# A four-layer graph network: the batch-norm stage's first linear layer kept in SBUF between its two uses

**Profile.** The page is one execution under the profiler, slowest core; times in us unless marked ns, Lnnn a source line. Parts: engine busy times, 40 slices in busy tenths (PEclk is TensorE's granted clock), DMA queues, the critical chain, the costliest instruction groups (busy, mean ns, idle before and its releaser), DMA issues.

```text
span 1502.7 us, 25237 instructions
## 1 busy us (share of the span) xinstructions
PE 1303.8 (87%) x7971; PEld 937.3 (62%) x7971; DVE 1004.8 (67%) x2986; ACT 806.4 (54%) x1554; POOL 329.4 (22%) x419
## 2 busy tenths in 40 slices
PE   7985688999999999999986689889987797969997
PEld 3743566666676766666664258776875575437774
DVE  4652476776776676777664278888988796136775
ACT  1321576777667777777774176567655342632221
POOL 0000122222221222222212022212221443013441
PEclk9996899999999999999998799999998899989999
DMA  8001222222221222221100000000000000000001
GB/s 235 3 1 51 76 64 64 63 54 55 55 52 51 60 56 63 63 63 48 46 21 1 5 1 1 1 0 0 0 0 0 1 0 0 0 0 21 28 28 36
DMA packets 47532, 51.28 MB, mean 34 GB/s; under 512 B 9017, under 2 KB 27504, under 8 KB 47472
## 3 DMA queue, kind: packets, MB, share of 16 engines
q1 hardware_dynamic: 47470, 50.53, 12.9%
HBM read 12.74 MB, written 4.19 MB: 11 GB/s over the span
## 4 chain that ended last, share of the span: by engine, by line
PE 65%; DVE 15%; ACT 9%; issue 5%; SPq 3%; POOL 1%; DMA 1%; DVEq 0%; ACTq 0%; POOLq 0%
PE bank L421 9%; PE bank L638 7%; PE bank L464 5%; PE bank L546 4%; PE bank L511 3%; PE bank L526 3%; PE bank L760 3%; SPq L377 3%; PE bank L749 2%; PE bank L754 2%; PE bank L661 2%; PE bank L615 2%; PE bank L663 2%; ACT arena L880 2%; PE bank L662 2%
## 5 line engine op out<-in xcount | busy, mean ns | idle before, releaser
L421 PEld LDWEIGHTS bank<-ident,arena 128*128 128x128 f32 x1616 | 198.5, 146 | 145.9 <-issue 82.6
L421 PE MATMUL bank<-ident,arena 128*128 128x128 f32 x1616 | 246.6, 284 | 48.3 <-DVE arena L1063 11.7
L1109 DVE CUSTOM_DVE_ANT_0 arena<-bank,maskb 128x512 f32<-128x512 f32 x256 | 171.3, 684 | 105.6 <-PE bank L526 105.6
L827 ACT ACTIVATE arena<-arena,negmax 128x512 f32<-128x512 f32 x256 | 184.0, 719 | 61.3 <-DVE negmax L1109 60.9
L1367 POOL TENSOR_SCALAR vpe<-mv 128x4 f32<-128x4 f32 x112 | 27.9, 249 | 680.3 <-DVE mv L1073 595.8
L526 PE MATMUL bank<-Ks,Qs 128*128 128x512 f32 x256 | 141.4, 554 | 26.2 <-ACT arena L832 13.1
L880 ACT ACTIVATE arena<-bank,lbias 128x512 f32<-128x512 f32 (+1 forms) x252 | 148.1, 634 | 21.5 <-PE bank L672 14.6
L638 PE MATMUL bank<-adjT,arena 128*128 128x512 f32 x256 | 132.3, 617 | 14.3 <-DVE arena L1186 14.3
L661 PE MATMUL bank<-rounded,Qs 128*128 128x512 f32 (+1 forms) x252 | 98.6, 391 | 32.6 <-DVE ag L1193 32.4
L1369 POOL TENSOR_TENSOR rstd<-vpe,halves 128x4 f32<-128x4 f32 x112 | 116.3, 1039 | 9.4
L1407 POOL CAST rounded<-H 128x512 fp32r (+1 forms) x72 | 65.6, 918 | 238.4 <-DVE H L1218 127.3
(11 more groups left out here) (249 smaller groups left out, 2813.2 us busy)
## 6 DMA issues: line engine op xcount, KB each, us to landing
Qs<-q_high SPq DMA_DIRECT2D x128, 64.0 KB, 2.0
Ks<-k_high SPq DMA_DIRECT2D x128, 64.0 KB, 2.0
Qs<-q_low SPq DMA_DIRECT2D x128, 64.0 KB, 2.0
Ks<-k_low SPq DMA_DIRECT2D x128, 64.0 KB, 2.0
arena<-in_x SPq DMA_DIRECT2D x16, 256.0 KB, 2.8
out<-arena SPq DMA_DIRECT2D x16, 256.0 KB, 2.3
arena<-in_adj SPq DMA_DIRECT2D x1, 1024.0 KB, 5.2
W<-in_L_gnn_W SPq DMA_DIRECT2D x2, 128.0 KB, 2.2
```

What stands on the lines that cost most here:

```text
L421: ins = tr(dst[:, t * P:(t + 1) * P], src(t), ident[:])
L827: go(prob[n % 4], prob[n % 4], ACT.Exp, bias=negmax[p][:, n:n + 1], scale=-1.0, accum_out=sums[p][:, n:n + 1]).then_inc(s["probs_ready"], 1)
L1109: v.tensor_tensor_reduce(out=prob[n % 4], in0=bank[n % 4][:, :], in1=maskb[:, tasks[n][0], :], scale=1.0, scalar=3.0e38, op0=ALU.add, op1= ...
```

**Starting point.**

| What | Value |
|---|---|
| median of 3 runs | 1506.89 us (1503.85 to 1507.11) |
| the profiled execution: its own time / its span | 1504.48 us / 1502.7 us |
| TensorE busy over the span (matmul) | 1303.8 us, 87% |
| VectorE, ScalarE, GpSimd busy over the span | 1004.8, 806.4, 329.4 us |
| first loop, 1166 to 1261 us: TensorE, VectorE, ScalarE, GpSimd busy | 84.8, 79.5, 35.6, 39.2 us of 95 |
| second loop, 1273 to 1328 us: the same | 54.8, 9.7, 32.2, 2.9 us of 55 |
| granted TensorE clock in these two stretches | 0.96, 0.97 |

**Task.**

```python
def _L2_gnn_ref(features, A, W1, b1, g1, be1, W2, b2, g2, be2):
    def _batchnorm(x, gamma, beta):
        mu = jnp.mean(x, axis=0)
        var = jnp.var(x, axis=0)
        return (x - mu) * jax.lax.rsqrt(var + EPS) * gamma + beta
    ...
    agg = jnp.einsum('nm,bmd->bnd', A_hat, features)
    x = agg.reshape(-1, d)
    h = jax.nn.relu(_batchnorm(x @ W1.T + b1, g1, be1))    # 128 -> 256
    out = h @ W2.T + b2                                     # 256 -> 128
    out = _batchnorm(out, g2, be2)
    return out.reshape(b, n, -1)
...
x = _layernorm(x + _L0_gnn_ref(...), axis=-1)
x = _layernorm(x + _L1_gnn_ref(...), axis=-1)
x = _layernorm(x + _L2_gnn_ref(...), axis=-1)
x = _layernorm(x + _L3_gnn_ref(...), axis=-1)
```

**Patch.** The first loop keeps the result of the first linear layer. ScalarE copies its two halves out of PSUM, the first to `H`, the second to one of two new places (`lin_even`, `lin_odd`, for even and odd batches), and VectorE takes the statistics from those copies. ScalarE's copy of the aggregate to `H` goes. The second loop drops the first linear layer: ScalarE's Relu reads the kept values. The bias of the second layer moves from ScalarE to VectorE, in a loop over single batches and no longer two and two. Scale and offset of the first batch norm are worked out for both halves at once, and GpSimd's split of the adjacency (`affine_select`) now follows them and writes to another place.

```diff
+        with nc.sbuf_tensor("split", [P, 8, N], F32) as split:
+            pass
         Qs = [sb(f"Qs{p}", [P, HEADS, N], F32R) for p in range(2)]
+        with nc.sbuf_tensor("lin_even", [P, 8 * N], F32) as lin_even:
+            pass
...
-        upT = slot(0, 4)
-        loT = slot(4, 4)
+        lin_odd = slot(0, 8).rearrange("p a b -> p (a b)")
+        upT, loT = split[:, 0:4, :], split[:, 4:8, :]
...
+        def second(b):
+
+            place, (i, off) = (lin_even, lin_odd)[b[1] % 2], b
+            if i is None:
+                return place[:, off // 2 * N:(off // 2 + 1) * N]
+            return place[:, bass.ds(i * N + off // 2 * N, N)]
...
-                        pe.wait_ge(s["c_bn_stats"], at(batch(b, -4)))
+                        pe.wait_ge(s["c_kept"], at(batch(b, -4)))
...
             with pe.Fori(0, PAIRS) as i:
                 for p in range(2):
-                    pe.wait_ge(s["bn1_ready"], 2)
                     pe.wait_ge(s["d_out"], nth(i, p))
-                    for c in range(2):
-                        ins = mm(bank[4 * p + 2 + c][:, :], V1T[:, c, :], H[:, bass.ds(i * 2 * N + p * N, N)], start=True, stop=True)
-                    ins.then_inc(s["d_mid"], 1)
-                for p in range(2):
                     pe.wait_ge(s["d_hr"], nth(i, p))
                     for c in range(2):
                         ins = mm(bank[4 * p][:, :], V2T[:, c, :], hr[p][:, c, :], start=c == 0, stop=c == 1)
...
+                nb, mb = batch(b, -1), batch(b, -3)
+                if on[3]:
+                    hold(act, "c_lin", at(mb))
+                    go(of_batch(H, mb), bank[4 + 2 * (1 - p)][:, :], ACT.Copy)
+                    go(second(mb), bank[4 + 2 * (1 - p) + 1][:, :], ACT.Copy).then_inc(s["c_kept"], 1)
...
-                    hold(act, "c_agg", at(nb))
-                    go(ag_high[1 - p][:], agg_bank(1 - p), ACT.Copy)
-                    go(of_batch(H, nb), agg_bank(1 - p), ACT.Copy).then_inc(s["c_agF"], 1)
+                    act.wait_ge(s["c_agg"], at(nb))
+                    go(ag_high[1 - p][:], agg_bank(1 - p), ACT.Copy).then_inc(s["c_agF"], 1)
...
-            act.wait_ge(s["bn1_ready"], 2)
+            act.wait_ge(s["bn1_ready"], 1)
             with act.Fori(0, PAIRS) as i:
                 for p in range(2):
-                    act.wait_ge(s["d_mid"], nth(i, p))
-                    for c in range(2):
-                        ins = go(hr[p][:, c, :], bank[4 * p + 2 + c][:, :], ACT.Relu, scale=affine1[:, c, 0:1], bias=affine1[:, c, 1:2])
-                    ins.then_inc(s["d_hr"], 1)
-                for p in range(2):
+                    b = (i, p)
                     hold(act, "d_lin", nth(i, p))
-                    go(H[:, bass.ds(i * 2 * N + p * N, N)], bank[4 * p][:, :], ACT.Identity, bias=c1("L2_gnn_b2")) \
-                        .then_inc(s["d_out"], 1)
+                    go(hr[p][:, 0, :], of_batch(H, b), ACT.Relu, scale=affine1[:, 0, 0:1], bias=affine1[:, 1, 0:1])
+                    go(hr[p][:, 1, :], second(b), ACT.Relu, scale=affine1[:, 0, 1:2], bias=affine1[:, 1, 1:2]).then_inc(s["d_hr"], 1)
...
+            v.sem_inc(s["d_lin"], 2)
...
-                    hold(dve, "c_lin", at(mb))
+                    hold(dve, "c_kept", at(mb))
...
-                        ins = v.bn_stats(stats1[:, c, place], bank[4 + 2 * (1 - p) + c][:, :])
+                        ins = v.bn_stats(stats1[:, c, place], of_batch(H, mb) if c == 0 else second(mb))
...
-            for c in range(2):
-                link(bn_finish(stats1[:, c, :], ccol("L2_gnn_b1", c), ccol("L2_gnn_g1", c), ccol("L2_gnn_be1", c), affine1[:, c, :], c))
-                v.sem_inc(s["bn1_ready"], 1)
+            bn_finish(stats1, 2, ccols("L2_gnn_b1"), ccols("L2_gnn_g1"), ccols("L2_gnn_be1"), affine1[:, 0, :], affine1[:, 1, :], 0) \
+                .then_inc(s["bn1_ready"], 1)
...
-                    hold(dve, "d_out", nth(i, p, 1, 1))
-                    v.bn_stats(stats2[:, bass.ds(i * 12 + p * 6, 6)], H[:, bass.ds(i * 2 * N + p * N, N)]).then_inc(s["d_stat"], 1)
+                    hold(dve, "d_lin", nth(i, p, base=2))
+                    v.tensor_scalar(of_batch(H, (i, p)), bank[4 * p][:, :], ccol("L2_gnn_b2"), None, ALU.add).then_inc(s["d_out"], 1)
+                    hold(dve, "d_out", nth(i, p, base=2))
+                    v.bn_stats(stats2[:, bass.ds(i * 12 + p * 6, 6)], of_batch(H, (i, p))).then_inc(s["d_stat"], 1)
...
-            for n in range(3):
-                pool.wait_ge(s["bn1_var"], n + 1)
+            for n in range(2):
+                w = 2 - n
+                pool.wait_ge(s["bn_var"], n + 1)
...
-                if n == 1:
+                if n == 0:
+                    pool.wait_ge(s["bn1_ready"], 1)
                     for t in range(NT):
                         g.affine_select(out=upT[:, t, :], in_=adjT[:, t, :], compare_op=ALU.is_gt, fill=0.0, base=t * P,
                                         pattern=[[-1, N]], channel_multiplier=1)
```

More of the change, by code:

```diff
@@ L262, in program @@
             c_stats c_aggr c_var c_rstd c_normed c_turned c_x2 c_agg c_agF c_lin c_bn_stats
-            bn1_var bn1_rstd bn1_ready d_mid d_hr d_lin d_stat d_out bn2_ready split_ready
+            bn_var bn_rstd bn1_ready c_kept d_hr d_lin d_stat d_out bn2_ready split_ready
             e_bn e_z e_z_turned n1_stats n1_aggr n1_var n1_rstd n1_normed n1_turned e_x3 e_lin e_hk_a e_hk_b e_out
@@ L892, in step @@
             def step(b, p, on, first):
-                nb = batch(b, -1)
+                nb, mb = batch(b, -1), batch(b, -3)
[3 more added lines that the diff above has]
+                    go(second(mb), bank[4 + 2 * (1 - p) + 1][:, :], ACT.Copy).then_inc(s["c_kept"], 1)
                 if on[1]:
@@ L1294, in _, with bn_finish @@
             dve.wait_ge(s["c_bn_stats"], NB)
[L1296 to L1300, removed]
+            def bn_finish(stats, n, bias, gain, shift, scale, offset, rank):
+                for c in range(n):
+                    ins = v.bn_aggr(small[:, 2 * c:2 * c + 2], stats[:, c, :])
+                ins.then_inc(s["bn_var"], 1)
+                mean = small[:, 0:2 * n].rearrange("p (c k) -> p c k", k=2)[:, :, 0]
+                dve.wait_ge(s["bn_rstd"], rank + 1)
+                link(v.tensor_tensor(scale, gain, small[:, 22:22 + n], ALU.mult))
@@ L1301, in bn_finish @@
                 if bias is not None:
-                    link(v.tensor_tensor(small[:, 4:5], small[:, 0:1], bias, ALU.add))
-                    link(v.tensor_tensor(small[:, 4:5], small[:, 4:5], bias, ALU.subtract))
-                else:
-                    link(v.tensor_copy(small[:, 4:5], small[:, 0:1]))
-                link(v.tensor_tensor(small[:, 5:6], dst[:, 0:1], small[:, 4:5], ALU.mult))
-                return v.tensor_tensor(dst[:, 1:2], shift, small[:, 5:6], ALU.subtract)
-            for c in range(2):
-                link(bn_finish(stats1[:, c, :], ccol("L2_gnn_b1", c), ccol("L2_gnn_g1", c), ccol("L2_gnn_be1", c), affine1[:, c, :], c))
-                v.sem_inc(s["bn1_ready"], 1)
+                    link(v.tensor_tensor(small[:, 24:24 + n], mean, bias, ALU.add))
@@ new lines, in bn_finish, with ccols @@
+                    link(v.tensor_tensor(small[:, 24:24 + n], small[:, 24:24 + n], bias, ALU.subtract))
+                else:
+                    link(v.tensor_copy(small[:, 24:24 + n], mean))
+                link(v.tensor_tensor(small[:, 26:26 + n], scale, small[:, 24:24 + n], ALU.mult))
+                return v.tensor_tensor(offset, shift, small[:, 26:26 + n], ALU.subtract)
+            def ccols(name):
+                return cols[:, col[name]:col[name] + 2]
+            bn_finish(stats1, 2, ccols("L2_gnn_b1"), ccols("L2_gnn_g1"), ccols("L2_gnn_be1"), affine1[:, 0, :], affine1[:, 1, :], 0) \
+                .then_inc(s["bn1_ready"], 1)
@@ L1318, in _ @@
+                    v.bn_stats(stats2[:, bass.ds(i * 12 + p * 6, 6)], of_batch(H, (i, p))).then_inc(s["d_stat"], 1)
             dve.wait_ge(s["d_stat"], NB)
-            bn_finish(stats2[:, :], None, ccol("L2_gnn_g2"), ccol("L2_gnn_be2"), affine2[:, :], 2).then_inc(s["bn2_ready"], 1)
+            bn_finish(stats2[:, :].rearrange("p (o n) -> p o n", o=1), 1, None, ccol("L2_gnn_g2"), ccol("L2_gnn_be2"),
+                      affine2[:, 0:1], affine2[:, 1:2], 1).then_inc(s["bn2_ready"], 1)
             def step(b, p, on, first):
@@ L1420, in _ @@
             run_pipe(pool, step, 4)
-            for n in range(3):
-                pool.wait_ge(s["bn1_var"], n + 1)
-                g.tensor_scalar(small[:, 2:3], small[:, 1:2], EPS, None, ALU.add).then_inc(s["pool_step"], 1)
+            for n in range(2):
+                w = 2 - n
+                var = small[:, 0:2 * w].rearrange("p (c k) -> p c k", k=2)[:, :, 1]
+                pool.wait_ge(s["bn_var"], n + 1)
+                g.tensor_scalar(small[:, 20:20 + w], var, EPS, None, ALU.add).then_inc(s["pool_step"], 1)
                 pool.wait_ge(s["pool_step"], n + 3)
```

(5 more changed lines are left out.)

**Predicted.** The prediction took TensorE to bound the second loop, and VectorE and GpSimd to set the first loop's step. From 1506.9 us it took 26.2 for the second loop and 1 between the loops: 1479.7, said as 1480 us, range 1475 to 1488.

**Outcome.** The kernel now needs 1.8% less time.

The changed kernel takes 1478.07 us (1477.91 to 1480.31, 4 runs) against 1506.38 us before (1503.85 to 1507.11, 4 runs): a ratio of 0.982, 95% interval 0.9804 to 0.9835, 28.3 us less. The profiled execution took 1480.31 us, its span is 1478.6 us; between the two profiled spans lie 24.1 us.

What follows compares the result with a forecast made beforehand.

Steps and rivals of the forecast that it cites:

- Second loop: Loop applying the batch norm: bound by TensorE, it falls from 57.4 us to 31.2 us with the cold start, saving 26.2 us.
- 29.2 us of chain: Second loop: the recomputed first linear layer's share of the chain of waits, 5.21 + 7 x 3.43 us, goes.
- ScalarE's two Relus: Second loop: time ScalarE needs for two Relus when refilling a buffer of hidden values, 1.45 us.
- the start of the matmuls behind them: Second loop: TensorE follows ScalarE's two Relus 0.07 us later.
- the slow start: Second loop: TensorE's first group after its idle time costs 1.8 us more than the others.
- A batch's matmuls: Second loop: matmul work left per batch for the second linear layer, 3.52 / 2 = 1.76 us.
- the 0.40 us: Second loop: ScalarE starts 0.40 us after the last of four matmuls was issued.
- Between the loops: Stretch between the two loops over the batches: 1 us saved on balance.
- one of two chains of small steps: Between the loops: one normalisation chain goes, its one-column VectorE steps up to 0.54 us beside GpSimd's selects; about 4 us.
- two copies and two Relus: Between the loops: copies out of PSUM and Relus ahead of the first matmul come in, about 2.7 us.
- First loop: Step stays 5.67 us, set by VectorE and GpSimd; ScalarE's copy leaving and its two new copies cost or give nothing.
- The way to slower: First loop: SBUF statistics and GpSimd delay each other, 1 us per statistic, 32 us back, 1512 us; slower by over 0.2%: 0.03.

**Why the prediction was right, and where its terms were off.**

**The cause.** The kernel is 28.3 us faster (1506.38 to 1478.07 us) because TensorE no longer computes the first linear layer a second time in the loop that applies the batch norm. In that loop TensorE had next to no gaps (a pair of batches took 6.95 us, of which 16 matmul instructions make up all but 0.09), so each matmul taken out was time, until the round trip between TensorE and ScalarE set the pace: 29.2 us of matmuls went and 24.6 us were won there. With those matmuls alone put back, and nobody reading them, the kernel took 1501.86 us, 23.8 us more, and the loop 56.6 us instead of 32.8; with half of them 1488.8 us and 42.9 us. With the layer back, all the rest of the change was still in, and that kernel was 1 to 6 us faster than the kernel before (ratio 0.9976, 0.996 to 0.9993).

**Second loop, forecast 57.4 to 31.2 us, measured 57.4 to 32.8.** The mechanism was named rightly: 29.2 us of chain go, and not all of it is won. With TensorE relieved, the two buffers of hidden values set the pace, as each is refilled only once the batch two before has left TensorE. A pair of batches was put at 3.68 us and takes 3.82. The mis-sized terms are ScalarE's two Relus, put at 1.45 us from rows where they read PSUM and taking 1.52 us on values in SBUF (the second starts 0.72 us after the first and lasts 0.80), and the start of the matmuls behind them, put at 0.07 us and taking 0.14. Eight times 0.14 us are 1.1 us. The other 0.5 us are the slow start, put at 1.8 us more than a later group and 6.09 - 3.82 = 2.3 us in this profile. That is scatter and no error of the term: in the run with ScalarE's old copy back in the first loop, whose second loop is the same code, this loop took 32.4 us, which leaves 1.8 us over eight pairs of 3.82. Two terms were also read loosely, and cancel. A batch's matmuls take 1.72 us, not 1.76, which held half of the 0.09 us gap of a pair; and the 0.40 us run from the end of those 1.76, while from the issue of the last matmul to ScalarE's start it was about 0.8 us. Their sum, 2.16 us from the first matmul to the Relu, came out as 2.15. That the buffers set the pace was tested: with four of them TensorE ran through, the loop took 29.2 us and the kernel 1474.37 us.

**Between the loops, forecast 1 us saved, measured 0.8.** From the last matmul of the first loop to the first of the second, 8.6 us became 7.8. The forecast was that one of two chains of small steps goes, for about 4 us, and that two copies and two Relus come in, for about 2.7 us. The chain went; ScalarE's copies in front and the two Relus behind take most of it back. In the kernel before, VectorE's steps of one column took up to 0.55 us beside GpSimd's selects and 0.16 us without them; with the selects put behind, all took 0.16 us. The Trainium skill, in "SBUF — State Buffer", Who interferes with whom, says that a VectorE instruction with two inputs in SBUF and a GpSimd instruction that reads SBUF hold each other up; the 0.55 against 0.16 us agree. This stretch was not tested alone.

**First loop, forecast no change, measured none that can be told from scatter.** The argument was that VectorE and GpSimd set its step of 5.67 us, so that ScalarE's copy leaving the aggregate's path gives nothing and its two new copies cost nothing. The step is 5.67 us after the change as before. With the old copy put back in its place the kernel took 1478.73 us, 0.7 us more, where 9.4 us were due if it had been on the path. It was near the path: the copy put back ended 0.07 us before the norm that VectorE was busy with. From VectorE's first `BATCH_NORM_AGGREGATE` to the start of the loop's last matmul it took 97.0 us before, 95.9 after, and 96.7 to 97.2 in the four experiments. Over half of that 1.1 us lies in the second step of the loop, which took 6.63 us before, 6.01 after and 6.48 to 7.33 in the experiments; every other step took 5.65 to 5.69 us in all six.

**The way to slower did not come.** It was feared that statistics read from SBUF would be held up by GpSimd's root. They took 0.68 to 0.70 us each beside it, where the same instruction takes 0.69 to 0.70 us in the second loop with GpSimd idle, and the root kept its 1.04 us. The same section of the Trainium skill says that a VectorE instruction with at most one input in SBUF, outside of certain fast modes, does not contend with GpSimd; these numbers agree.

**The sum.** 26.2 + 1 = 27.2 us were forecast. The second loop and what lies between the loops gave 24.6 + 0.8 = 25.4 us in the profiled executions, the medians 28.3. That the sum comes within 1.1 us of the medians is in part luck: 1.6 us too much were counted for the second loop, and the medians hold some 3 us that the traces don't assign.

**What to carry to other kernels.**

Where one engine runs without gaps through a loop, as TensorE did here, recomputing on it costs its full time, and keeping the result is worth that time down to where the next limit stands: work out that next limit first, here two buffers and the round trip through ScalarE (3.82 us a pair, against 3.44 us of matmul alone). Then lift it as well, since doubling the small buffers gave another 3.7 us, of which 3.2 to 3.6 us stood in the loop itself. The price of keeping was room in SBUF (16 batches of 512 float32 values, 32 KiB on each partition, for the second half alone) and copies and statistics in the loop before. These could not be told from scatter here, as they fit into a wait of the cycle that sets that loop's step; look for the cycle, not for the busiest engine.

**What the runs showed of the hardware.**

- The part of the program ahead of the first loop, the same code in all six kernels, ended at 1167.2 us in the profiled execution of the kernel before, 1169.5 after, and 1172.3, 1172.3, 1164.7 and 1167.3 in the four experiments. So spans differ by up to 7.6 us for reasons outside of the change, while the last stretch took 172.0 to 172.2 us in all. Some 2.4 us of it come at the very start, in six matmuls of the first 16 us. The chain of waits of the kernel before and, below it, of the kernel after:

```profile
10.07 2.57 PE bank L433 x6
10.23 5.00 PE bank L444 x6
```

  They took 2.57 to 2.59 us in the kernel before and in the runs with four buffers and with the old copy back, and 5.00 us in the other three, and the +2.3 us by which the kernel after was behind the kernel before at the first loop is of this size. Why they took twice the time stays open, as the granted clock reads 1.00 there in both. The rest gathers further on and was not traced. Differences of a few us can only be read from the stage itself.
- TensorE comes out of the pause between the loops with a slow clock. The stretches of the kernel after, by the windows view (us; busy of PE, PEld, DVE, ACT, POOL; granted clock; DMA share; GB/s):

```profile
1266.00:1273.50 7.50, 0.00 (x0) 0.00 (x0) 3.87 (x11) 2.55 (x5) 2.79 (x6) 0.65 0.00 0
1273.50:1279.50 6.00, 5.90 (x8) 2.56 (x9) 1.45 (x2) 2.89 (x4) 3.75 (x9) 0.59 0.00 0
1279.50:1306.50 27.00, 25.88 (x57) 9.38 (x55) 20.23 (x28) 19.75 (x26) 0.00 (x0) 1.00 0.00 0
```

  TensorE idled for 7.8 us, and the granted clock, 0.65 on average in that pause, is 0.59 in the first 6 us of the second loop, near the lower of its two levels (1.2 of 2.4 GHz), and full behind it; single matmul instructions took up to 1.19 us there against 0.59. How long it stays low differs: in the first 3 us of the loop it was 0.50 in the kernel after and in the runs with four buffers and with the old copy back, and in the next 3 us 0.69, 0.99 and 0.83. Against the pace of their later batches, these loops lost 2.3, 1.7 and 1.8 us at the start. The Trainium skill, in "TensorE: Matmul & The Clock Gate", What's actually happening, says that the slow clock is the default and that activity lifts it; the trace agrees.
